# Recurrent chains in two halves of the feature chunks

**Profiler page.** One profiled execution on the slowest core, in us unless ns is written; L12 is line 12 of the kernel. 1 busy time (PEld: TensorE's weight loads), 2 busy tenths in 40 slices (PEclk: granted clock), 3 DMA queues, 4 the chain that ended last, 5 costly groups with the idle time before them and its releaser, 6 DMA issues. The chain is left out here.

```text
span 10590.4 us, 655847 instructions
## 1 busy us (share of the span) xinstructions
PE 9892.1 (93%) x306958; PEld 8414.1 (79%) x306959; DVE 4657.3 (44%) x19169; ACT 2422.3 (23%) x11035; POOL 313.4 (3%) x739
## 2 busy tenths in 40 slices
PE   6777789999999889999999889999999899999999
PEld 4444589898889779999899778989898777777776
DVE  3333335555555345555555245555555233333333
ACT  1111112222222112222222122222222111111111
POOL 0000000000000000000000000000000000000000
PEclk9999999999999999999999999999999999999999
DMA  2011350000000530000000710000000800000000
GB/s 92 28 36 36 112 229 5 5 5 5 5 5 5 199 136 5 5 5 5 5 5 5 283 51 5 5 5 5 5 5 22 312 9 6 8 7 6 7 6 14
DMA packets 107472, 447.79 MB, mean 42 GB/s; under 512 B 14977, under 2 KB 64129, under 8 KB 79714
## 3 DMA queue, kind: packets, MB, share of 16 engines
q1 hardware_dynamic: 71138, 379.08, 9.2%
q10 hardware_dynamic: 28672, 12.60, 0.4%
q0 software_dynamic: 5120, 16.78, 0.4%
HBM read 360.11 MB, written 48.30 MB: 39 GB/s over the span
## 5 line engine op out<-in xcount | busy, mean ns | idle before, releaser
L122 PE MATMUL bank<-weights,h_gru 128*2 128x128 f32 x131072 | 4041.7, 274 | 121.6 <-DVE h_gru L732 115.3
L122 PEld LDWEIGHTS bank<-weights,h_gru 128*2 128x2 f32 x131072 | 3465.5, 111 | 436.5 <-DVE h_gru L732 269.0
L122 PE MATMUL bank<-weights,h_leaky 128*2 128x128 f32 (+1 forms) x65536 | 2183.0, 273 | 230.4 <-ACT h_leaky L618 229.7
L122 PE MATMUL bank<-weights,rh_run 128*2 128x128 f32 (+1 forms) x65536 | 2195.2, 274 | 33.9 <-DVE rh_run L715 13.0
L122 PEld LDWEIGHTS bank<-weights,h_leaky 128*2 128x2 f32 (+1 forms) x65536 | 1760.2, 97 | 527.0 <-ACT h_leaky L618 516.3
L122 PEld LDWEIGHTS bank<-weights,rh_run 128*2 128x2 f32 (+1 forms) x65536 | 1614.5, 97 | 571.9 <-DVE rh_run L715 561.8
L713 DVE STREAM_TRANSPOSE r_t_run<-bank 128x128 f32<-128x128 f32 x2048 | 650.2, 317 | 1174.8 <-PE bank L122 1174.7
L738 DVE STREAM_TRANSPOSE l_t_run<-bank 128x128 f32<-128x128 f32 x2048 | 649.8, 317 | 636.2 <-PE bank L122 513.1
L730 DVE STREAM_TRANSPOSE h_t_run<-bank 128x128 f32<-128x128 f32 x2048 | 649.9, 317 | 623.2 <-PE bank L122 616.7
L613 ACT ACTIVATE l_gate_and_h_run<-l_t_run 128x8 f32<-128x8 f32 x2048 | 444.6, 217 | 1798.2 <-DVE l_t_run L738 1798.2
L610 ACT ACTIVATE cand_and_keep_run<-h_t_run 128x8 f32<-128x8 f32 x2048 | 443.0, 216 | 1686.8 <-DVE h_t_run L730 1686.8
(11 more groups left out here) (157 smaller groups left out, 4192.3 us busy)
## 6 DMA issues: line engine op xcount, KB each, us to landing
weights<-in_w_key SPq DMA_DIRECT2D x64, 2048.0 KB, 11.1
weights<-in_w_value SPq DMA_DIRECT2D x64, 2048.0 KB, 12.4
ada_w_run<-in_w SPq DMA_DIRECT2D x16, 1024.0 KB
xin_run<-expert_in SPq DMA_DIRECT2D x256, 48.0 KB, 9.5
expert_out<-yo_run ACTq DMA_DIRECT2D x256, 48.0 KB, 6.9
weights<-in_wg SPq DMA_DIRECT2D x12, 1024.0 KB, 16.2
weights<-in_ug SPq DMA_DIRECT2D x12, 1024.0 KB, 21.9
expert_in<-zeros_run SPq DMA_DIRECT2D x16, 576.0 KB
```

Source lines behind the costliest of these rows:

```text
L122: last = pe.matmul(bank[32 * j:32 * j + m, 0:P], states[:, q, :], w[:, q, j * P:(j + 1) * P], start=False, stop=(q == KC - 1), tile_positi ...
```

**Old kernel.**

| what | value |
|---|---|
| profiled execution, its own time | 10592.15 us |
| its span in the profile | 10590.4 us |
| TensorE matmul busy | 9892.1 us (93%), 306958 instructions |
| TensorE weight load busy | 8414.1 us (79%) |
| VectorE busy | 4657.3 us (44%), 19169 instructions |
| ScalarE busy | 2422.3 us (23%), 11035 instructions |
| mean granted TensorE clock | 0.984 of full speed |

**Reference program.**

```python
# leaky unit (layer 0)
gate = jax.nn.sigmoid(h @ Wh.T + z_t @ Wz.T + b)
h_new = jnp.tanh(h * leak + gate * z_t)
# GRU (layer 2)
z = jax.nn.sigmoid(xzt + h @ U_z + vz)
r = jax.nn.sigmoid(xrt + h @ U_r + vr)
hh = jnp.tanh(xht + r * h @ U + vh)
h_new = (1.0 - z) * h + z * hh
```

**Change tried.** In all stages the chains of R and H are cut into two halves, chunks 0 and 1 and chunks 2 and 3: two transposes of 128x64, two activations of 128x4, two products or two scans. The products r*h and the new state are signalled by half, and TensorE waits for the first half, multiplies its two chunks, then waits for the second. The leaky chain is cut in the same way in the first stage alone, where there is no GRU. Z is not cut, and neither is the leaky chain beside a GRU. The ring of GRU states is laid out with the half as the outermost index, so that the two scans write contiguous rows; the copies and sums on GpSimd that touch these rings become two instructions each.

```diff
-def turned(t, s):
-    return t[:, 0:P].rearrange("p (c r) -> p c r", c=KC)[:, :, B * s:B * s + B]
+def turned(t, s, c):
+    return t[:, 0:P].rearrange("p (c r) -> p c r", c=KC)[:, c, B * s:B * s + B]
+ALL = slice(0, KC)
+HALVES = (slice(0, KC // 2), slice(KC // 2, KC))
...
+def gru_pairs(ring, f, n):
+    return ring.rearrange("p (f n x) -> p f n x", f=2, x=S)[:, f, n, :]
+def gru_states(ring, f):
+    return ring.rearrange("p (f n c e) -> p f c n e", f=2, c=KC // 2, e=2)[:, f, :, :, 1]
...
+def squares(t, c):
+    return t[:, 32 * c.start:32 * c.stop]
...
-def matvec(pe, bank, w, states):
+def matvec(pe, bank, w, states, chunks=ALL):
     m = states.shape[2]
-    for q in range(KC):
+    for q in range(KC)[chunks]:
         for j in range(NG):
-            last = pe.matmul(bank[32 * j:32 * j + m, 0:P], states[:, q, :], w[:, q, j * P:(j + 1) * P],
+            last = pe.matmul(bank[32 * j:32 * j + m, 0:P], states[:, q - chunks.start, :], w[:, q, j * P:(j + 1) * P],
...
+    parts_l = (ALL,) if with_g else HALVES
+    n_l, n_g = len(parts_l), len(HALVES)
...
 # TensorE
-                        pe.wait_ge(g_h, st + 1)
-                        matvec(pe, bank[R][p], k.ug[:, R], second(k.h_gru[:])[:, :, state_window(u)]).then_inc(r_ps, 1)
-                        matvec(pe, bank[Z][p], k.ug[:, Z], second(k.h_gru[:])[:, :, state_window(u)]).then_inc(z_ps, 1)
+                        for c, half in enumerate(HALVES):
+                            pe.wait_ge(g_h, n_g * st + c + 1)
+                            last = matvec(pe, bank[R][p], k.ug[:, R], gru_states(k.h_gru[:], c)[:, :, state_window(u)], half)
+                        last.then_inc(r_ps, 1)
+                        for c, half in enumerate(HALVES):
+                            last = matvec(pe, bank[Z][p], k.ug[:, Z], gru_states(k.h_gru[:], c)[:, :, state_window(u)], half)
+                        last.then_inc(z_ps, 1)
...
-                        pe.wait_ge(rh_ready, st + 1)
-                        matvec(pe, bank[H][p], k.ug[:, H], rh[:, :, 0:B * (s + 1)]).then_inc(h_ps, 1)
+                        for c, half in enumerate(HALVES):
+                            pe.wait_ge(rh_ready, n_g * st + c + 1)
+                            last = matvec(pe, bank[H][p], k.ug[:, H], rh[:, half, 0:B * (s + 1)], half)
+                        last.then_inc(h_ps, 1)
...
 # ScalarE
-                        act.wait_ge(pre_r, st + 1)
-                        act.activation(gr[:], turned(tr, s), ACT.Sigmoid).then_inc(r_gate, 1)
+                        for c, half in enumerate(HALVES):
+                            act.wait_ge(pre_r, n_g * st + c + 1)
+                            act.activation(gr[:, half, :], turned(tr, s, half), ACT.Sigmoid).then_inc(r_gate, 1)
...
-                        act.wait_ge(pre_h, st + 1)
-                        act.activation(first(add_g[:]), turned(th, s), ACT.Tanh).then_inc(cand, 1)
+                        for c, half in enumerate(HALVES):
+                            act.wait_ge(pre_h, n_g * st + c + 1)
+                            act.activation(first(add_g[:])[:, c], turned(th, s, half), ACT.Tanh).then_inc(cand, 1)
...
 # VectorE
-                        dve.transpose(tr[:], bank[R][p][:, 0:P]).then_inc(pre_r, 1)
-                        dve.wait_ge(r_gate, st + 1)
-                        dve.tensor_tensor(at(rh, s), gr[:], h, ALU.mult).then_inc(rh_ready, 1)
+                        for half in HALVES:
+                            dve.transpose(squares(tr, half), squares(bank[R][p], half)).then_inc(pre_r, 1)
+                        for c, half in enumerate(HALVES):
+                            dve.wait_ge(r_gate, n_g * st + c + 1)
+                            dve.tensor_tensor(at(rh, s, half), gr[:, half, :], gru_state(k.h_gru[:], before)[:, c], ALU.mult).then_inc(rh_ready, 1)
...
-                        dve.transpose(th[:], bank[H][p][:, 0:P]).then_inc(pre_h, 1)
-                        dve.wait_ge(cand, st + 1)
-                        dve.tensor_tensor_scan(pairs_at(k.h_gru, u + 1), times_g[:], add_g[:], 0.0, ALU.mult, ALU.add).then_inc(g_h, 1)
+                        for half in HALVES:
+                            dve.transpose(squares(th, half), squares(bank[H][p], half)).then_inc(pre_h, 1)
+                        for c, half in enumerate(HALVES):
+                            dve.wait_ge(cand, n_g * st + c + 1)
+                            dve.tensor_tensor_scan(gru_pairs(k.h_gru[:], c, u + 1), some_pairs(times_g, 0, c), some_pairs(add_g, 0, c),
+                                                   0.0, ALU.mult, ALU.add).then_inc(g_h, 1)
...
-                        dve.transpose(tl[:], bank[L][p][:, 0:P]).then_inc(l_pre, 1)
-                        dve.wait_ge(l_gate, st + 1)
-                        dve.tensor_tensor_scan(up[:], x_ring[:, p, 2 * S * s:2 * S * s + 2 * S], add_l[:], 0.0, ALU.mult, ALU.add).then_inc(l_summed, 1)
+                        for part in parts_l:
+                            dve.transpose(squares(tl, part), squares(bank[L][p], part)).then_inc(l_pre, 1)
+                        for c, part in enumerate(parts_l):
+                            dve.wait_ge(l_gate, n_l * st + c + 1)
+                            f = None if with_g else c
+                            dve.tensor_tensor_scan(some_pairs(up, 0, f), some_pairs(x_ring[:, p], s, f), some_pairs(add_l, 0, f),
+                                                   0.0, ALU.mult, ALU.add).then_inc(l_summed, 1)
```

More of the change, by code:

```diff
@@ L61, in grouped, with at @@
     return t.rearrange("p (c b) -> p c b", b=B)
-def turned(t, s):
-    return t[:, 0:P].rearrange("p (c r) -> p c r", c=KC)[:, :, B * s:B * s + B]
-def at(ring, n):
-    return ring[:, :, B * n:B * n + B]
+def turned(t, s, c):
+    return t[:, 0:P].rearrange("p (c r) -> p c r", c=KC)[:, c, B * s:B * s + B]
+ALL = slice(0, KC)
+HALVES = (slice(0, KC // 2), slice(KC // 2, KC))
+def at(ring, n, c=ALL):
+    return ring[:, c, B * n:B * n + B]
 def load_leaky(sp, k, dram):
@@ L92, in wait_alone, with by_half, one_of_pairs, first @@
     engine.sem_inc(k.passed, 1)
[L95 to L106, removed]
+def by_half(t):
+    return t.rearrange("p (f c) b -> p f c b", f=2)
+def one_of_pairs(pairs, e):
+    return pairs.rearrange("p (f b c e) -> p f c b e", f=2, b=B, e=2)[:, :, :, :, e]
+def first(pairs):
+    return one_of_pairs(pairs, 0)
+def second(pairs):
+    return one_of_pairs(pairs, 1)
+def gru_pairs(ring, f, n):
+    return ring.rearrange("p (f n x) -> p f n x", f=2, x=S)[:, f, n, :]
+def gru_states(ring, f):
+    return ring.rearrange("p (f n c e) -> p f c n e", f=2, c=KC // 2, e=2)[:, f, :, :, 1]
+def gru_state(ring, n):
+    return ring.rearrange("p (f n b c e) -> p f c n b e", f=2, b=B, c=KC // 2, e=2)[:, :, :, n, :, 1]
+def as_they_lie(pairs):
+    return pairs.rearrange("p (f x e) -> p f x e", f=2, e=2)[:, :, :, 1]
+def gru_as_they_lie(ring, n):
+    return ring.rearrange("p (f n x e) -> p f n x e", f=2, x=S // 2, e=2)[:, :, n, :, 1]
+def squares(t, c):
+    return t[:, 32 * c.start:32 * c.stop]
+def some_pairs(t, n, f=None):
+    return t[:, 2 * S * n:2 * S * n + 2 * S] if f is None else t[:, 2 * S * n + S * f:2 * S * n + S * f + S]
 def state_window(u):
@@ L536, in _ @@
                     if with_g:
-                        pe.wait_ge(g_h, st + 1)
-                        matvec(pe, bank[R][p], k.ug[:, R], second(k.h_gru[:])[:, :, state_window(u)]).then_inc(r_ps, 1)
-                        matvec(pe, bank[Z][p], k.ug[:, Z], second(k.h_gru[:])[:, :, state_window(u)]).then_inc(z_ps, 1)
+                        for c, half in enumerate(HALVES):
[5 more added lines that the diff above has]
+                        last.then_inc(z_ps, 1)
                     elif with_l:
-                        pe.wait_ge(l_h, st + 1)
-                        matvec(pe, bank[L][p], k.wh, k.h_leaky[:, :, state_window(u)]).then_inc(l_ps, 1)
+                        for c, half in enumerate(parts_l):
+                            pe.wait_ge(l_h, n_l * st + c + 1)
+                            last = matvec(pe, bank[L][p], k.wh, k.h_leaky[:, half, state_window(u)], half)
+                        last.then_inc(l_ps, 1)
                     if with_g:
-                        pe.wait_ge(rh_ready, st + 1)
-                        matvec(pe, bank[H][p], k.ug[:, H], rh[:, :, 0:B * (s + 1)]).then_inc(h_ps, 1)
+                        for c, half in enumerate(HALVES):
+                            pe.wait_ge(rh_ready, n_g * st + c + 1)
+                            last = matvec(pe, bank[H][p], k.ug[:, H], rh[:, half, 0:B * (s + 1)], half)
+                        last.then_inc(h_ps, 1)
                     if with_l and with_g:
@@ L599, in _ @@
                     if with_g:
-                        act.wait_ge(pre_r, st + 1)
-                        act.activation(gr[:], turned(tr, s), ACT.Sigmoid).then_inc(r_gate, 1)
+                        for c, half in enumerate(HALVES):
+                            act.wait_ge(pre_r, n_g * st + c + 1)
```

(58 more changed lines are left out.)

**Outcome.** Faster: a run takes 1.6% less time than it did.

The kernel after takes 10419.57 us, the median of 4 runs (10414.94 to 10423.76), against 10593.38 us before: a ratio of 0.9837, 95% interval 0.982 to 0.9854. That is 174 us faster, inside the forecast range (10170 to 10430) and a little over half of the 312 us that were summed.

The account below looks back on a forecast made before the run. The prediction took a chain, not TensorE, to bound the recurrent steps; 4096 x 0.07 + 512 x 0.05 = 312 us of gain gave 10280 us, range 10170 to 10430.

Parts of the forecast that it names:

- the 312 us that were summed: Whole kernel: forecast gain, 4096 x 0.07 us for cut GRU chains plus 512 x 0.05 us for solo leaky steps.
- The chain, not TensorE's work, bounds the steps, and the early first half shortens it: Recurrent steps: a chain binds them, 3.96 us a step with both units; halving shortens the time until the first half is ready.
- 0.07 us for each cut link: Two links in each of 2048 GRU steps: a 64-column transpose takes about 245 ns, not 317, saving 0.07 us each.
- the solo leaky link: Each of 512 solo leaky steps: loads wait 0.82 us for the state; the cut was to save 0.05 us.
- where 0.2 had been estimated: Cut chains: the second half follows some 0.2 us behind the first; the first half's 0.40 us of H's loads covers it.
- In the paired steps the gain of 0.14 stays within TensorE's idle 0.28 + 0.09 us, so it is kept: Steps with leaky unit and GRU: TensorE idles 0.28 us before H's loads, 0.09 before R's, so 0.14 us is kept.
- The strongest way to slower: VectorE's extra instructions or waits inside a product: 0.05 us lost in 2048 steps would give 10694 us; slower had chance 0.08.

**Why the prediction was right in range and direction, and where it missed.**

The forecast was 10280 us; the kernel took 10419.57, against 10593.38 before. The change made each link of the chains shorter, and in the steps with the leaky unit and the GRU together about three quarters of the gain were lost again: TensorE's instructions no longer came in time, and TensorE still had work in hand when the state came.

**The chain, not TensorE's work, bounds the steps, and the early first half shortens it: right.** With all instructions cut but TensorE made to wait for both halves, the kernel took 10783.54 us, slower than the 10584 us of the kernel before beside it; with the early start it takes 10419.57. The whole gain is the early start on chunks 0 and 1.

**0.07 us for each cut link: right, a little low.** A link is the time from the start of a transpose to the first load of the next product. The gain was worked out from the transpose (317 ns for 128 columns) and came out as 0.076 us from R's transpose to H's first load, 0.090 from H's transpose to R's, and 0.095 for the solo leaky link, forecast at 0.05. The half transpose takes 229 ns. In the stage with the GRU alone both gains are kept in full: 3.951 to 3.783 us a step, 86 us in 512 steps, and the first stage gave 48 us. The second half came 0.13 us behind the first, where 0.2 had been estimated.

**"In the paired steps the gain of 0.14 stays within TensorE's idle 0.28 + 0.09 us, so it is kept": this step failed.** Of 0.14 x 1536 = 215 us forecast for these steps, 55 came. The idle time between bursts was read as time that TensorE could give up. Two things stood in it.

- *The instruction supply, the main loss.* A paired step is 136 weight loads and 136 matmuls. They arrive in packets of 16384 bytes, 256 instructions each; an undisturbed step of 3.843 us uses one up each 3.62 us, where 3.952 us before made it 3.72. The loads of one paired stage stood still inside a product with nothing to wait for 123 times, 35.2 us (29 times, 9.2 us before), and nearly every such pause ended 1.2 to 1.6 us after the end of a packet. Steps with a pause, and some lengthened ones without, raise the mean paired step from 3.843 to 3.942 us; before, from 3.952 to 3.978. The extra is 0.073 x 1536 = 112 us. It may be somewhat too low: with L's instructions halved in the kernel before, where no pause is left, each of these stages still has 19 long steps, so some 0.01 of the 0.026 us before was not the pauses'. With L (the leaky unit's product beside a GRU) built of half as many instructions that stream the same columns, which leaves out two of the product's four chunks, no pause was left and the kernel took 10240.64 us; the same edit in the kernel before took off only 19 us. With L's columns halved and all instructions kept, pauses became more common (203 of 511 steps, 133 after) and the kernel took 10364.05 us. So the count of instructions makes the pauses, and streaming does not. That it is their supply is shown by where the pauses stand: 422 of 424 distances between successive pauses are multiples of 128 loads, give or take one, and 128 loads with 128 matmuls are one packet, while a step has 136. What is not shown is why a pause ends only some 1.4 us after the packet's end, and why a packet is not asked for earlier. With 28 bare semaphore increments in place of 32 left out loads and matmuls, the paired step took 7.06 us, which says nothing on the supply.
- *TensorE's own backlog.* R's loads begin 0.108 us after the projection's last load (0.198 before), with the projection (the product of the coming inputs that stands between L and R) still streaming, and R's result comes 0.056 us later (1.211 against 1.155 us). The 0.09 us of idle time between loads was not idle in the matmuls. With L's instructions halved this stretch was 1.202 us, and 1.158 with the projection left out as well; with L's columns halved, where the projection was done 0.53 us before R, it was 1.163.

The paired step's account closes: 0.166 us from the two links, less 0.056 of backlog, less 0.073 of pauses, is 0.037, and 3.978 - 3.942 is 0.036.

**That the time fell inside the range was in part luck.** The links gave more than forecast, and this made up for some of what the paired steps lost. With 0.14 us from the two links and 0.05 from the solo leaky one, and the losses as measured, an estimate from these figures is 0.14 x 512 + 0.05 x 512 + (0.14 - 0.056 - 0.073) x 1536 = 114 us, so about 10480 us, outside the range.

The Trainium skill, "Runtime: NRT & Kernel Launch", section "Instruction fetch mechanics", says that each sequencer refills its instruction memory in 16 KiB blocks of 256 instructions by DMA. The traces agree: packets of 16384 bytes, and 49152 instructions fewer took away exactly 192 of them. So does the distance between the pauses, a multiple of 256 instructions. The same section calls the cost of crossing a block mostly hidden. Here it was hidden at one block each 4.09 us (no pause), mostly hidden at one each 3.74 us in the kernel before (a pause in 6 to 9% of them), and no longer at one each 3.71 us in the kernel after (25 to 28%); the measurement decides.

**The strongest way to slower (the extra instructions on VectorE push Z's transpose and the product (1 - z) * h too far back, or the waits inside a product leave a bubble) did not come.** In the stage with the GRU alone, the waits inside R and H are the same, and the time from H's first load to its transpose stayed at 1.138 us.

**What to carry to other kernels.**

Before a chain is shortened beside an engine that is busy for 90% of the time, look at three things in that engine's row: the idle time between bursts, the matmuls that are still streaming when a burst's loads are done, and how many instructions it takes in per microsecond. A stretch of small, unrolled matmuls can be bound by its instruction count, which the busy share does not show; pauses inside a burst that are put down to "issue" are the sign, and 29 of them in 512 steps were there in the kernel before. With L's instructions halved in both kernels the cut was worth 324 us instead of 174, so the thing to look for is a form of the products with fewer instructions. No run here has such a form that is whole: the one measured leaves out two of L's four chunks, and what a whole product of wider instructions would cost in streaming is not shown.

**What the runs showed of the hardware.**

- The faster TensorE goes through 272 loads and matmuls a step, the more of the 543 packets of a paired stage come with a pause; with 240 a step none of 479 did. The time per packet is worked out from the undisturbed step, as step x 256 / instructions.

| run | undisturbed step, us | one packet each, us | packets with a pause |
|---|---|---|---|
| cut, TensorE waits for both halves | 4.05 | 3.81 | 5 to 11 |
| before | 3.95 | 3.72 | 34 to 47 |
| after | 3.84 | 3.62 | 137 to 150 |
| after, half the columns of L | 3.79 | 3.57 | 209 to 214 |
| after, half the instructions of L | 3.83 | 4.09 | 0 |

- A pause stands at one place of the packet of 256 instructions (422 of 424 distances between pauses), and ends 1.2 to 1.6 us after the packet's end.
- Some steps after the cut take 3.97 us though they hold no pause of their own (114 of 511); 37 of them come right behind a step with a pause. They go with the pauses when L's instructions are halved.
- Bare semaphore increments between its matmuls cost TensorE 0.115 us each; a wait of its own cost some 0.08 us in the steps that held one (3.870 against 3.786 us, the run without the projection).
- A 128x64 transpose out of PSUM takes 229 ns against 317 for 128x128, and two in a row are through in 0.38 us; two activations of 128x4 in a row take 0.34 us against 0.21 for one of 128x8. Hence the second half is only some 0.13 us behind the first.
